# Interleaving the token layers of two batches in a hybrid network kernel, and an earlier turn for GpSimd's drive products in its scan

## What was changed

It does three things. First, `POOL_LEAD` goes from 2 to 4: GpSimd makes a drive product four units ahead. Second, the five blocks of the token stage, with their barriers, become one unrolled block of 16 phases: attention of batches 0 and 1, MLP of 0 and 1, the next layer likewise, then batches 2 and 3. The buffers `t`, `t_next` and `haug` get two copies; the layer norm of phase p + 1 is cut in three parts (center, variance, scale) that VectorE runs inside phase p. The fuse groups of two batches (8) stand ahead of the phases, and the other 8 in phases 1 to 7. The output of batches 0 and 1 stands at phases 8 and 9, that of 2 and 3 at the end. Third, the two additions of bias and residual in the MLP go from VectorE to GpSimd.

```diff
-POOL_UNITS, POOL_LEAD, B_RING = (19, 23, 27, 31, 35, 47), 2, 2
+POOL_UNITS, POOL_LEAD, B_RING = (19, 23, 27, 31, 35, 47), 4, 2
+PHASES = 4 * BATCH
+OUT_PHASE = (8, 9, 16, 16)
+FUSE_PHASE = (1, 2, 3, 4, 4, 5, 6, 7)
+SQUARE_AFTER, ROOT_AFTER = (5, 3), 5
+CENTER_AFTER, VARIANCE_AFTER, SCALE_AFTER = 1, 4, 6
-        t = sb("t", [128, TILES, C])
-        haug = sb("haug", [128, TILES, C + 1])
+        t = sb("t", [128, 2, TILES, C])
+        haug = sb("haug", [128, 2, TILES, C + 1])
 # PE
+                for i in range(1, first):          # first = 8
+                    fuse(i)
+                    turn_rows(i - 1)
+                turn_rows(first - 1)
+                for p in range(PHASES):
+                    for b in finished(p):
+                        turn_out(b)
+                    for i in due(FUSE_PHASE, p):
+                        fuse(first + i)
+                    if phase_of(p)[2]:
+                        mlp(p)
+                    else:
+                        attention(p)
+                    for i in due(FUSE_PHASE, p):
+                        turn_rows(first + i)
 # ACT, attention: after the turn of chunk 5, and at the end
+                        if p + 1 < PHASES and c == SQUARE_AFTER[0]:
+                            squares(p + 1)
+                    if p + 1 < PHASES:
+                        roots(p + 1)
 # ACT, MLP: squares after chunk 3, roots after chunk 5
 # DVE
+                def attention(p):
+                    center(p + 1)
+                    for i in due(FUSE_PHASE, p):
+                        add_input(2 * CONV_GROUPS + i)
+                    variance(p + 1)
                     ... the five steps on gram ...
+                    scale(p + 1)
                     ... 8 additions tp + residual ...
+                def mlp(p):
+                    for c in range(CHUNKS):
                         ... 3 x (bias and relu, to_fp8) ...
+                        if p + 1 < PHASES:
+                            if c == CENTER_AFTER:
+                                center(p + 1)
+                            if c == VARIANCE_AFTER:
+                                variance(p + 1)
+                            if c == SCALE_AFTER:
+                                scale(p + 1)
-                        add_bias(c)
+            @block.gpsimd
+            def _(pool):
+                for p in range(PHASES):
+                    n, (b, layer, is_mlp) = nth(p), phase_of(p)
+                    if is_mlp:
+                        for c in range(CHUNKS):
+                            pool.wait_ge(t_taken, fills[MLP_O, p, c] + 1)
+                            y = y16[:, c % 2, :, :]
+                            pool.tensor_tensor(y, y, b2[:, layer, :, :], ALU.add).then_inc(y_biased, 1)
+                            pool.wait_ge(y_biased, CHUNKS * n + c + 1)
+                            pool.tensor_tensor(t[:, b % 2, tiles, :], t[:, b % 2, tiles, :], y, ALU.add).then_inc(t_step, 1)
```

More of the change, by code:

```diff
@@ L1193, in block_of @@
[L1193 to L1244, removed]
@@ new lines, in phase_of, with nth, residual_of, finished @@
+        def phase_of(p):
+            pair, rest = divmod(p, 8)
+            layer, rest = divmod(rest, 4)
+            mlp, m = divmod(rest, 2)
+            return 2 * pair + m, layer, bool(mlp)
+        def nth(p):
+            return 4 * (p // 8) + 2 * (p // 4 % 2) + p % 2
+        def residual_of(p):
+            b, layer, mlp = phase_of(p)
+            return (t_next if layer == 0 and not mlp else t)[:, b % 2, :, :]
+        def finished(p):
+            return [b for b in range(BATCH) if OUT_PHASE[b] == p]
@@ new lines, in batch_phase @@
+        fills, ATT_T, ATT_O, MLP_T, MLP_O, OUT_T = {}, 0, 1, 2, 3, 4
+        for p in range(PHASES + 1):
+            for b in finished(p):
+                for c in range(CHUNKS):
+                    fills[OUT_T, b, c] = len(fills)
+            if p == PHASES:
+                break
+            if phase_of(p)[2]:
+                fills[MLP_T, p, 0] = len(fills)
+                for c in range(CHUNKS):
+                    if c + 1 < CHUNKS:
+                        fills[MLP_T, p, c + 1] = len(fills)
+                    if c > 0:
+                        fills[MLP_O, p, c - 1] = len(fills)
+                fills[MLP_O, p, CHUNKS - 1] = len(fills)
+            else:
+                for kind in (ATT_T, ATT_O):
+                    for c in range(CHUNKS):
+                        fills[kind, p, c] = len(fills)
@@ new lines, in batch_phase, with _, load_group, fuse @@
+        with nc.Block() as block:
+            @block.sync
+            def _(sp):
+                def load_group(i):
+                    b, g = divmod(i, CONV_GROUPS)
+                    if i >= G_RING:
+                        sp.wait_ge(x1_ready, i - G_RING + 1)
+                    r = slice(g * GROUP_ROWS, (g + 1) * GROUP_ROWS)
+                    sp.dma_start(parts[:, i % G_RING, :, :, :].rearrange("c h k w -> c h (k w)"),
+                                 dw_dram[:, r, b, :, :].rearrange("c h k w -> c h (k w)")).then_inc(group_loaded[i % G_RING], 16)
+                    sp.dma_start(x0_group[:, i % G_RING, :],
+                                 x0_dram[:, b, g * GROUP_TOKENS:(g + 1) * GROUP_TOKENS]).then_inc(group_loaded[i % G_RING], 16)
+                for i in range(BATCH * CONV_GROUPS):
+                    load_group(i)
+                for b in range(BATCH):
+                    for c in range(CHUNKS):
+                        sp.wait_ge(t_taken, fills[OUT_T, b, c] + 1)
+                        sp.dma_start(out[b, :, c * CHUNK:(c + 1) * CHUNK], out_rows[:, c % 2, :]).then_inc(out_stored[c % 2], 16)
+                for i in range(2):
+                    sp.wait_ge(out_stored[i], 16 * BATCH * CHUNKS // 2)
+            @block.tensor
+            def _(pe):
+                def fuse(i):
+                    if i >= 2:
+                        pe.wait_ge(rows_taken, i - 1)
+                    pe.wait_ge(group_loaded[i % G_RING], 32 * (i // G_RING + 1))
+                    for half in range(2):
+                        r = slice(half * (GROUP_ROWS // 2), (half + 1) * (GROUP_ROWS // 2))
+                        for k in range(3):
+                            last = pe.matmul(convp[0:C, i % 2, half, :], wf[:, k, :], parts[:, i % G_RING, r, k, :],
+                                             start=k == 0, stop=k == 2)
+                    last.then_inc(conv_full, 1)
+                def turn_rows(i):
+                    pe.wait_ge(x1_ready, i + 1)
+                    for k in range(GROUP_TOKENS // TILE):
+                        half, j = divmod(k, 4)
+                        last = pe.transpose(convp[:, i % 2, half, j * C:j * C + C], x1[:, i % 2, k * TILE:(k + 1) * TILE],
+                                            ident[0:C, 0:C])
+                    last.then_inc(rows_full, 1)
+                def turn(p, c, kind, rows):
+                    fill = fills[kind, p, c]
+                    if fill >= 2:
+                        pe.wait_ge(t_taken, fill - 1)
+                    for j in range(4):
+                        last = pe.transpose(tp[0:rows, fill % 2, j * TILE:(j + 1) * TILE], haug[:, p % 2, 4 * c + j, 0:rows],
+                                            ident[:, :])
+                    last.then_inc(t_full, 1)
+                def attention(p):
+                    n, layer = nth(p), phase_of(p)[1]
+                    pe.wait_ge(ln_ready, p + 1)
+                    pe.wait_ge(t_taken, fills[ATT_T, p, 0])
+                    if p >= 4:
+                        pe.wait_ge(m_taken, 3 * CHUNKS * (nth(p - 4) // 2 * 2 + 2))
+                    for c in range(CHUNKS):
+                        turn(p, c, ATT_T, C + 1)
+                        for j in range(4):
+                            i = 4 * c + j
+                            last = pe.matmul(mp[0:C + 1, 0, 0:C + 1], haug[:, p % 2, i, :], haug[:, p % 2, i, :],
+                                             start=i == 0, stop=i == TILES - 1)
+                    last.then_inc(gram_full, 1)
+                    products = (
+                        (mp[0:C + 1, 1, 0:C], gram[:, 0, :], wv[:, layer, :]),
+                        (mp[0:C, 0, 0:C], gram[:, 1, 0:C], wk[:, layer, :]),
+                        (mp[0:C, 1, 0:C], gram[0:C, 2, 0:C], wff[:, layer, :]),
+                        (mp[0:C + 1, 0, 0:C], wq_t[:, layer, :], gram[0:C, 3, 0:C]),
+                    )
+                    for i, (into, lhs_t, rhs) in enumerate(products):
+                        pe.wait_ge(gram_step, 5 * n + i + 1)
+                        pe.matmul(into, lhs_t, rhs, start=True, stop=True).then_inc(small_mm, 1)
+                    pe.wait_ge(gram_step, 5 * n + 5)
+                    pe.wait_ge(t_taken, fills[ATT_O, p, 0])
+                    for c in range(CHUNKS):
+                        fill = fills[ATT_O, p, c]
+                        if c >= 2:
@@ L1245, in turn @@
                             pe.wait_ge(t_taken, fill - 1)
```

(240 more changed lines are left out.)

237 lines of the change are left out of this document (5 added, 232 removed).

## The program it belongs to

```python
# L0: two Mamba layers on seq (batch, 4096 tokens, 96), state size 16
for i in range(2):
    h = layernorm(seq); xs, z = split(h @ in_w)
    xc = silu(causal_conv4(xs)); dt, B, C = split(xc @ xproj_w)
    delta = softplus(dt @ dt_w + dt_b)
    state = exp(delta * A) * state_prev + delta * B * xc      # scan over the tokens
    seq = seq + ((sum_s state * C + D * xc) * silu(z)) @ out_w
x = batchnorm(fus_w @ [seq, gate(mean(x))]) + x
# L1
x = x + wf @ [dw3(gn(x)), dw5(gn(x)), dw7(gn(x))] + bf
# L2, L3 on t (batch, 4096 tokens, 96): linear attention (no softmax) and a quantised MLP
for layer in range(2):
    t = t + (q @ (k^T v) * mask) @ Wff + bff       # of layernorm(t)
    t = t + q_acc(q_acc(relu(W1 q_mul(LN(t)) + b1) @ W2) + b2)   # fp8 e5m2 products, fp16 sums
```

## The kernel as it stood

| what | value |
|---|---|
| median of 3 runs | 4486.12 us (4483.58 to 4486.44) |
| the profiled execution | 4482.26 us, span 4480.5 us, mean granted TensorE clock 0.904 |
| busy shares | PE 83%, DVE 75%, ACT 53%, POOL 60% |
| the scan, 1000 to 2000 us | busy us: PE 929, DVE 942, ACT 664, POOL 889 |
| depthwise, 3360 to 3600 us | PE busy 240 of 240 us, granted clock 1.00 |
| token stage, first block (fuse of batch 0) | starts at 3616.5 us; first layer norm at 3656.17 us |
| one fuse group on PE, full clock | 5.39 us, and 0.82 us of turning |
| one token block, 4068 to 4275 us | busy us of 207: PE 133.63, DVE 119.61, ACT 71.12; clock 0.68 |
| output part of attention, 4198 to 4210 us | PE busy 12.00 of 12.00 us, granted clock 0.50 |
| Gram part of attention, 4187 to 4193 us | PE busy 6.00 of 6.00 us, granted clock 1.00 |
| other evictions of ACT in the MLP | h 96x512 to fp8 593 ns, y 128x384 491 ns |

### One profiled run, no edit

The page is one execution under the profiler, slowest core; times in us unless marked ns, Lnnn a source line. Parts: engine busy times, 40 slices in busy tenths (PEclk is TensorE's granted clock), DMA queues, the critical chain, the costliest instruction groups (busy, mean ns, idle before and its releaser), DMA issues. The chain is left out here.

```text
span 4480.5 us, 40183 instructions
## 1 busy us (share of the span) xinstructions
PE 3702.4 (83%) x11136; PEld 1706.8 (38%) x11136; DVE 3379.6 (75%) x4090; ACT 2379.8 (53%) x3961; POOL 2700.2 (60%) x2198
## 2 busy tenths in 40 slices
PE   6999999999999999999989999986079976656654
PEld 2333333333333333333333333322079954444443
DVE  3999999999999999999999999996310026565655
ACT  5676666676666766666766667662211113333433
POOL 4888989889898888988889888886000000000000
PEclk8999999999999999999999999998589986767666
DMA  3555555555555555555555555554755450202000
GB/s 91 170 167 157 168 158 169 168 162 164 156 162 174 170 157 164 158 171 168 159 166 158 158 176 166 157 159 140 179 142 150 146 140 1 71 0 70 0 14 15
DMA packets 246442, 607.25 MB, mean 136 GB/s; under 512 B 56495, under 2 KB 90418, under 8 KB 245086
## 3 DMA queue, kind: packets, MB, share of 16 engines
q1 hardware_dynamic: 210654, 535.73, 40.3%
q10 hardware_dynamic: 35584, 69.23, 5.3%
HBM read 553.77 MB, written 72.56 MB: 140 GB/s over the span
## 5 line engine op out<-in xcount | busy, mean ns | idle before, releaser
L785 POOL TENSOR_TENSOR prod<-states,c_rows 128x512 f32<-128x512 f32 x1536 | 1931.8, 1278 | 250.2 <-DVE states L715 225.2
L715 DVE TENSOR_TENSOR_SCAN states<-decay,carry,bpsum 128x512 f32<-128x512 f32 x1344 | 1683.1, 1264 | 0.0
L444 PE MATMUL ypsum<-prod,identity 128*128 128x512 f32 x3072 | 1614.8, 609 | 1.2 <-POOL prod L785 1.0
L550 ACT ACTIVATE decay<-delta,decay_rate 128x512 f32<-128x512 f32 x1344 | 934.3, 711 | 314.5 <-DVE states L715 308.9
L695 DVE TENSOR_TENSOR bpsum<-bpsum,dx 128x512 f32<-128x512 f32 x1344 | 909.6, 677 | 101.7 <-PE bpsum L437 89.7
L444 PEld LDWEIGHTS ypsum<-prod,identity 128*128 128x128 f32 x3072 | 589.3, 196 | 447.0 <-issue 293.3
L437 PE MATMUL bpsum<-b_rows,select 96*128 96x512 bf16 x1344 | 526.7, 392 | 234.9 <-DVE states L715 232.1
L437 PEld LDWEIGHTS bpsum<-b_rows,select 96*128 96x128 bf16 x1344 | 130.4, 97 | 977.3 <-DVE states L715 681.6
L1015 PE MATMUL convp<-image,band_w 128*128 128x252 f32 (+3 forms) x1440 | 332.8, 394 | 18.9 <-DMA image<-normed_map 18.9
L1015 PEld LDWEIGHTS convp<-image,band_w 128*128 128x128 f32 x1440 | 332.0, 325 | 19.5 <-issue 19.0
L715 DVE TENSOR_TENSOR_SCAN states<-bpsum,carry,drive 128x512 f32<-128x512 f32 x192 | 245.0, 1276 | 87.7 <-issue 66.2
(11 more groups left out here) (184 smaller groups left out, 4361.0 us busy)
## 6 DMA issues: line engine op xcount, KB each, us to landing
c_rows<-bc_map SPq DMA_DIRECT2D x512, 512.0 KB, 3.9
c_rows<-bc_map SPq DMA_DIRECT2D x512, 256.0 KB, 4.0
b_wide<-bc_map ACTq DMA_DIRECT2D x128, 256.0 KB, 4.3
band_rows<-tap_bands SPq DMA_DIRECT2D x64, 360.0 KB, 5.7
band_w<-band_rows SPq DMA_DIRECT2D x96, 240.0 KB, 3.8
depthwise_map<-dw_sums ACTq DMA_DIRECT2D x48, 384.0 KB, 4.4
dw_parts<-depthwise_map SPq DMA_DIRECT2D x16, 1152.0 KB, 13.0
b_wide<-bc_map ACTq DMA_DIRECT2D x128, 128.0 KB, 4.6
```

What stands on the lines that cost most here:

```text
L444: pe.matmul(ypsum[:, group % Y_BANKS, :], identity[:, :], prod[:, n % P_RING, :], start=s == 0, stop=s == STATES - 1).then_inc(summed, 1)
L550: act.activation(into, delta[k % 2][:, g, :], ACT.Exp, scale=decay_rate[:, ORDER[k][0], g, s:s + 1]).then_inc(done, 1)
L715: dve.tensor_tensor_scan(states[:, n % H_RING, :], by, add, carry[:, at, u:u + 1], ALU.mult, ALU.add).then_inc(scanned, 1)
L785: pool.tensor_tensor(prod[:, n % P_RING, :], states[:, n % H_RING, :], c_rows[:, n // C_STATES % C_RING, n % C_STATES, :], ALU.mult).then_ ...
```

## Timing with the edit

Faster: a run takes 3.1% less time than it did.

| | before | after |
|---|---|---|
| median, 4 runs each | 4484.85 us | 4347.04 us (4346.0 to 4348.0) |
| ratio | 1 | 0.9692, 95% interval 0.9680 to 0.9705 |
| profiled span | 4480.5 us | 4345.6 us |
| last scan starts | 3097.2 us | 3048.0 us |
| token stage starts, and lasts | 3616.5 us, 864.0 us | 3569.2 us, 776.4 us |

The kernel is 138 us faster, 91 us short of the forecast 4256 us. The scan gave 49 us (forecast 60). The token stage gave 88 us (864.0 - 776.4), where 170 were forecast. The stages between last 521 us against 519.

The account below looks back on a forecast made before the run. The prediction took a chain through the layer norms, not an engine, to bound the token stage. It summed 4486 - 170 (token stage) - 60 (scan) = 4256 us, range 4200 to 4315.

Parts of the forecast that it names:

- The scan: Scan: drive products four units ahead remove most of VectorE's 87.7 us wait before pooled units; PE takes some back, -60 us.
- The token stage: Token stage: interleaving two batches, with layer norms moved into the other batch's phases, was to save about 170 us.
- The chain bounds the token stage: Token stage: a chain, not an engine, sets the time; PE stands still in each layer norm of 17.4 us.
- the layer norm leaves it: Token stage: most of 16 x 17.4 = 278 us of layer norm leaves the path, not all.
- In the MLP ACT becomes the limit: MLP phases: ACT sets 2.86 us a chunk, GpSimd's additions free little; 37 us instead of 46, about 80 us saved.
- three stalls of the fp16 ring: MLP phases: with the square, three stalls of the fp16 buffers were counted in the 37 us of a phase.
- its case for a slower kernel: Whole kernel: layer norm parts block VectorE's queue, GpSimd slows VectorE, scan products come late; 4510 us, slower at 0.03.
- Attention: Attention phases: 31 us instead of 43, with 14.5 us before the small products; eight save about 96 us.
- the clock would rise: Attention's output part: a shorter PE pause may lift the clock of 0.50; no size given.
- that attention start about 20 us later: Token stage front: the 8 fuse groups ahead of the phases delay the first attention by about 20 us.
- go partly under other work: Token stage: later fuse groups, barriers and part of the outputs overlap other work, about even with the 20 us delay.

## Afterwards

### Why the prediction was right in its direction and too large in size

The main cause of the faster time is the layer norm that no longer stands alone between the phases of one batch, and beside it the earlier turn of GpSimd's drive products in the scan. The second brings 49 us: with it alone the kernel took 4434.01 us. The interleaving, with GpSimd's additions, brings the other 87, and 92 with the additions left on VectorE (4342.05 us). 49 and 87 make 136; measured were 138 (4484.85 to 4347.04 us). Nearly the whole miss lies in the token stage, which gave 88 us where 170 were forecast.

- **The scan: right, 49 us for 60.** The prediction said that VectorE's 87.7 us of idle time before scans of pooled units (those whose drive product GpSimd makes) would go and TensorE would take some back. With the lead of four units put alone into the kernel before, the time was 4434.01 us against 4482.69. That idle time fell to 0.9 us, and 37 us came back in front of the scaling of other units (101.7 to 138.5 us), mostly waits for TensorE's broadcast of B.
- **The chain bounds the token stage, and the layer norm leaves it: right.** An attention phase went from 43.4 us (46.8 in the second layer) to 34.05 us, an MLP phase from 46.1 to 43.1 us, each with its layer norm. The layer norm itself took 17.4 us.
- **The step that failed: "In the MLP ACT becomes the limit ... the square and three stalls of the fp16 ring make it 37 us instead of 46."** It was 43.1 us. The eight MLP phases saved about 35 us (369 to 334) where the forecast had 80. Two things in that step were wrong.
  - GpSimd's additions were put in at no cost. They do cost: VectorE's relu went from 348 to 488 ns in the mean, its scale operation from 3.36 up to 3.91 us, and a GpSimd addition of 0.91 us lasted 3.90 us beside one. With the additions cut to one feature of 96 the kernel took 4312.72 us and an MLP phase 38.85 us. So they cost 34 us, most of what is missing here. With them back on VectorE it took 4342.05 us: the third part of the change, the move to GpSimd, brought nothing. The prediction had put slower VectorE operations only into its case for a slower kernel.
  - The stalls were put down to the ring of four fp16 buffers. With eight the kernel took 4346.73 us, the same. The chunk loop runs through three in-order queues: VectorE's casts release TensorE's product, that releases ScalarE's copy of the chunk's output, and ScalarE's next thirds stand behind it. A part of 3.4 to 6.9 us on VectorE stops all three, and the queue that could have used the time gets it too late. With the layer norm parts of the MLP phases cut to one tile of 32 an MLP phase took 30.4 us and the kernel 4262.3 us, so 12.7 us of a layer norm's 17.4 were still on the path there; the forecast had 37 - 28.7 = 8.3.
- **Attention: 34.05 us for 31.** The 14.5 us to the first copy of the Gram matrix came as forecast. The output part stayed at the granted clock of 0.50, 1.71 us a chunk. The forecast left 8.8 us for it behind the scale part (31 - 14.5 - 4 - 3.7); it was 11.7 us (4236.1 to 4247.8 us), at TensorE's pace. The prediction had held it possible that the clock would rise; it did not. The eight phases saved 88 us where the forecast had 96: it had left out that those of the second layer took 46.8 us before, and that made up for most of this.
- **The first layer norm was counted twice.** The forecast took it out of the first attention phase (43 us to 31) and had that attention start about 20 us later. It starts 75.2 us into the stage, before it was 57, so the 20 are about right. But the 57 us have the same layer norm in them. The stage before that layer norm lasted 39.7 us, and with the layer norm still ahead of the first attention the sum needed +35 there and not +20, hence 17 us of the miss by this working.
- **The later fuse groups and outputs "go partly under other work": wrong.** A group costs 6.2 us in an attention phase (40.2 - 34.05) and 5.4 us in an MLP phase (48.5 - 43.1); TensorE starts the phase with it, and the transposes wait. The output of a batch at the head of a phase costs 12.5 us (46.6 - 34.05). All that stands outside the phases behind the first attention's start took 95 us (170 - 75.2); before it was as much (135 - 39.7).
- **The sum.** With the layer norms counted in the phases, 16 phases took 729 us before and about 606 after (8 x 34.05, 7 x 43.1 and 31.9 for the last MLP): -123, where the forecast had -176. All else, fuse groups in front and between, outputs and block changes, went from 135 to 170 us, where the forecast had +6. Together 82 us of the miss of 91; the scan, 11 us short, covers the rest to within 2 us.

The turns that VectorE and GpSimd took show in the timeline of an MLP phase. The Trainium skill, SBUF — State Buffer, section "Who interferes with whom", says that the two engines share a pair of SBUF ports under an exclusive lock, held for the whole instruction, and that a VectorE operation contends if it is a copy, cast or tensor_scalar in a two-port mode, or has two SBUF inputs while GpSimd reads SBUF; a reduction does not. The trace agrees: the scale operation (two SBUF inputs) and the addition behind it ended 0.8 us apart, the relus grew, and the reductions stayed at 3.35 us beside GpSimd (3345 to 3353 ns). The casts grew little, from 419 to 436 ns in the mean.

What stays open: how much of the 12.7 us would go if the layer norm parts were cut finer and spread over all chunks, and what the merged block without its barriers is worth by itself. Neither was tried.

### What to carry to other kernels

Before work is spread into another loop, count what the loop's engines wait for each other, not their busy shares: a part longer than the loop's slack stops every in-order queue in it, and a deeper buffer at one place can just move the wait to the next, as it did here. When work is moved between phases, count each piece once: what leaves one place may still stand in another. Work moved from VectorE to an idle GpSimd was not free here, as the two met on SBUF operands; look at the mean time of VectorE's operations before and after, as a move can give back all that it takes. A product that one engine makes for another by a fixed lead should lead by enough to cover what the maker does in between; here one number, 4 for 2, gave 49 us, and other leads were not timed.

### What the runs showed of the hardware that was not expected

- The output part of attention, TensorE busy 10.00 of 10.00 us, ran after the change at a granted clock of 0.50 (1.2 GHz) from its start to its end. Before the change it began at full clock (2.4 GHz) and fell to 0.50 within 1.5 us, though the engine did not stop. The rows, kernel before first, then after (window, length, busy us by engine, granted clock third from the end); the output part starts at 4103.75 us before and at 4198.4 us after:

```profile
4104.00:4105.00 1.00, 1.00 (x11) 1.00 (x11) 0.08 (x1) 0.00 (x0) 0.00 (x0) 1.00 0.00 0
4105.00:4106.00 1.00, 1.00 (x7) 1.00 (x7) 0.48 (x1) 0.00 (x0) 0.00 (x0) 0.57 0.00 0
4107.00:4116.00 9.00, 9.00 (x44) 9.00 (x44) 2.79 (x5) 0.00 (x0) 0.00 (x0) 0.50 0.00 0
```

```profile
4218.00:4224.00 6.00, 6.00 (x67) 6.00 (x66) 2.71 (x1) 4.32 (x5) 0.00 (x0) 1.00 0.02 4
4228.50:4232.40 3.90, 2.55 (x8) 1.59 (x8) 0.99 (x5) 0.09 (x1) 0.00 (x0) 0.50 0.00 0
4198.40:4213.00 14.60, 14.17 (x64) 13.80 (x64) 7.33 (x9) 0.00 (x0) 0.00 (x0) 0.50 0.00 1
```

The Gram part (4218 to 4224 us), as busy, ran at 1.00. Ahead of the output part the engine had, in the kernel before, four small products with waits of 0.35 us between them; after the change it had stood idle for 4.2 us in wait for the first copy of the Gram matrix, and the small products already ran at 0.50, 0.64 us for 0.41. A busy row is therefore not a row at full clock.

- GpSimd's additions of 4 elements a partition (the kernel with one feature of 96) took 222 ns in fp16 and 208 ns in fp32 in the median. Single ones took up to 2131 and 507 ns, which lifts the mean of the fp16 ones to 556 ns: even a small addition can last long beside VectorE's work.
